# Output rows added by GpSimd and value biases added to the values, in a four-layer attention kernel on eight cores

## Chip, cores and metric

One Trainium2 chip, eight cores. Each core computes four of the 32 batches with the same weights; nothing is exchanged between cores. The metric is the device time in microseconds of the slowest core, the median of three runs. All data are 32-bit floats.

## What is computed

Four attention layers, one after another, on `x` (32 batches of 64 tokens, 256 wide) and a context of the same shape. Cut to what matters here:

```python
x = L0(x, ctx)                        # attention over channels, 64x64 weights
for a in (1, 2):                      # L1: two cross-attentions, 16 heads of 128
    h = layer_norm(x, ln_a)
    q, k, v = h @ wq + bq, ctx @ wk + bk, ctx @ wv + bv        # k, v get one bias token more
    x = x + softmax(q k / sqrt(128)) v @ wo_a + bo_a
h = layer_norm(x, ln_mlp)
x = x + gelu(h @ w_fc1 + b_fc1) @ w_fc2 + b_fc2
# L2: 32 query heads, 8 key heads of 8 channels
x = ln(softmax(q k) (ctx @ Wv + bv) @ Wo + bo + x) * gamma + beta
# L3: queries x; keys and values of ctx (masked) and of x itself
y = softmax(mask(q k)) ([ctx, x] @ v_w + v_b) @ out_w + out_b + x
out = gelu(rmsnorm(y) @ mlp_w1 + b1) @ mlp_w2 + b2 + x
```

What the change is about are the row biases: `bo_1`, `bo_2`, `b_fc2` (one row of 256 each, added to every token) and the value biases `bv` of L2 and `v_b` of L3 (added to every value).

## The kernel before

There are two phases with a barrier between them. `phase_first` computes L0, L1 with its MLP, and ahead of time those products of L2 and L3 that need the context alone; `phase_last_layers` computes the rest.

The first phase follows one list of steps, `STEPS` (line 33 on), written out by hand; PE goes through it in that order, and ScalarE, VectorE and GpSimd go through lists of their own that end in the same steps (`LATER`). Weights come as a stream of 40 blocks of 512 KB, which SyncE loads in order into six raw buffers (line 277). ScalarE makes the high half of a block (`high`, line 610), GpSimd the low half (`low`, line 319), each three blocks ahead of PE's use; SyncE loads block n once the low half of block n - 6 is made. Every product with such weights is three products of halves, marked fp32r. PE's products of plain fp32 appear as two matmuls each in the trace.

A layer of L1 consists, per group of four heads, of the steps queries, scores, normalize, turn (probabilities are transposed and copied), context and outputs, with keys and values of the next layer between them. The outputs of all groups are summed in one PSUM bank, `o_ps`; at the layer's end (step norm, or add behind the MLP) VectorE adds that bank to the residual `x_res` (line 889) and starts the layer norm; GpSimd computes its rsqrt, ScalarE the normed rows, PE turns them (features).

The row biases get into `o_ps` through PE: step open (line 544) starts the sum with two products of a row of ones and the row's high and low half, and all products of outputs and down go on top (`start=False`, line 411). The halves are made once (step rows, lines 698 and 815). The value biases do not touch the values: since the weights of a softmax sum to one, `bv @ Wo` is a constant row. Step early 3 makes two constants on PE (line 438): `bo + bv @ Wo` of L2 and `v_b @ out_w` of L3, five products of 256 columns; VectorE moves the first into `o_const2` and adds the second to `o_bias` (lines 903, 904). They are added in the second phase by GpSimd (lines 1070 and 1052). The steps early 0 to 2 compute the context's keys and values of L2 and L3; ScalarE moves the values into block-diagonal operands (lines 662 and 669, the latter with the mask as a scale).

SyncE's queue also carries small loads at set places of the stream: the three rows as one row of 768 behind block 4 (line 295), and behind block 18 the `late_loads`, seventeen loads of operands of L2 and L3 (line 298).

In the second phase PE computes per half p of the tokens the latent projections (queries, keys, values of L3, line 1086), preceded by a turn (line 1165) and followed by scores (line 1202); VectorE then takes the maximum of four units (line 1394) and subtracts it (line 1396).

Of the kernel before, what the change touches and what calls it, by code (L numbers as in the profile page):

```python
# [5 lines left out]
F32 = mybir.dt.float32  # L6
# [26 lines left out]
def first_phase_steps():  # L33


    def attention(a, spare):

        s = [("queries", a, 0), ("queries", a, 1), ("scores", a, 0), ("queries", a, 2), ("normalize", a, 0), spare[0], ("turn", a, 0), ("scores", a, 1),
             ("queries", a, 3), ("normalize", a, 1), ("context", a, 0), spare[1], ("turn", a, 1), ("scores", a, 2), spare[2], ("open", a, 0), ("normalize", a, 2), ("context", a, 1),
# [4 lines left out]
    def norm(i, spare, last):  # L44
# [7 lines left out]
    s += norm(1, [("keys", 1, 3), ("values", 1, 0)], [("values", 1, 1), ("early", 0, 3)])  # L52
    s += attention(1, [("values", 1, 2), ("values", 1, 3), None, None, None, None])
    s += norm(2, [("early", 0, 0), ("early", 0, 1)], [("early", 0, 2)])
    return s + [("open", 2, 0), ("up", 0, 0), ("up", 0, 1), ("down", 0, 0), ("down", 0, 1), ("add", 0, 0)]
# [8 lines left out]
                ("normed", 0, 0), ("high", 0, 8), ("keys", 0, 3), ("features", 0, 0), ("high", 0, 9), ("rows", 0, 0), ("high", 0, 10)] + LATER  # L64
# [3 lines left out]
                ("features", 0, 0), ("values", 0, 1), ("values", 0, 2), ("values", 0, 3), ("rows", 0, 0)] + LATER  # L68
# [105 lines left out]
def phase_first(nc, A, G):  # L174
    q_scale = float(K1) ** -0.5
    with Mem(nc, "first", G.psum) as m:
# [18 lines left out]
        one, o_rows = m.sb("one", [1, P]), m.sb("o_rows", [1, 3, D])  # L195
        ones, o_hi, o_lo = m.sb("ones", [1, P], F32R), m.sb("o_hi", [1, 3, D], F32R), m.sb("o_lo", [1, 3, D], F32R)
# [26 lines left out]
        ident_step, v_in, v_apart, v_kept, v_spread_in, one_made, ones_rounded, o_high, o_split, ctx_high, ctx_split = m.sem_list("ident_step v_in v_apart v_kept v_spread_in one_made ones_rounded o_high o_split ctx_high ctx_split")  # L223
# [45 lines left out]
        with nc.Block() as block:  # L269
            @block.sync  # L270
            def _(sp):
                sp.dma_start(G.x_res[:, :, :], A["x_tok"]).then_inc(x_in, 16)
                sp.dma_start(w0[:, :, :], A["w0"]).then_inc(w0_in, 16)
                for n in range(len(STREAM)):
# [19 lines left out]
                    if n == 4:  # L294
                        sp.dma_start(o_rows[:, :, :], A["o_rows"]).then_inc(rows_in, 16)
                    if n == len(BLOCKS) // 2:
                        for dst, src in G.late_loads:
                            sp.dma_start(dst, src).then_inc(G.late_in, 16)

            @block.gpsimd  # L300
            def _(pool):
# [5 lines left out]
                pool.memset(one[:, :], 1.0).then_inc(one_made, 1)  # L307
# [13 lines left out]
                for step in POOL_STEPS:  # L321
# [45 lines left out]
            def _(pe):  # L367
# [29 lines left out]
                def by_tokens(step, x_hi, x_lo, first, parts):  # L397
# [4 lines left out]
                    wait_block(pe, G, n)  # L402
                    for f in parts:
# [132 lines left out]
                def open_outputs(i):  # L536

                    pe.wait_ge(ones_rounded, 1)
                    pe.wait_ge(o_split, 1)
                    pe.wait_ge(t0_dve, PAIRS)  # L540
                    if i:
                        pe.wait_ge(x_added, i)
                    for rows in (o_hi, o_lo):
# [1079 lines left out]
```

## Time and profile before

| | us |
|---|---|
| median of three runs (245.2 to 265.77) | 245.8 |
| the profiled execution | 243.57 |
| its slowest core's span, first to last instruction | 241.9 |
| spans of the eight cores | 238.6 to 241.9 |
| busy in the span: PE, VectorE, ScalarE, GpSimd | 218.4, 145.3, 130.7, 115.4 |

The profile is one execution, shown for its slowest core (core 2). A span leaves out what lies ahead of the first and behind the last instruction, here 1.7 us. PE's clock is granted as a share of 2.4 GHz. Rows of a timeline merge instructions of one line that follow one another; the number in front is the start of the first, the next one the time to the end of the last, and a bracket gives the engine's idle time ahead of it and what ended that.

### The profile page before, as it was taken

What the parts mean: (1) busy time and instruction counts of PE and PEld (TensorE: products, weight loads), DVE (VectorE), ACT (ScalarE), POOL (GpSimd) and SP (SyncE); (2) the same over time, 40 slices, a digit from 0 to 9 for tenths busy, and PEclk for the clock granted to TensorE, in tenths of its full rate; (3) what the DMA queues carried; (4) which work ended last, traced back from release to release, by engine and by line L of the source; (5) the groups of instructions that cost most, each with busy time, mean ns of one, the idle gap of its engine ahead of it and who ended that gap; (6) DMA issues with size and microseconds to landing.
All of it is one profiled execution on the core that took longest, in us unless ns stands there. A gap on an engine that the chain in (4) does not pass through costs nothing. (4 is left out here: it accounts for less than half of the span.)

```text
span 241.9 us, 5216 instructions; the slowest of 8 cores (238.6 to 241.9 us)
## 1 busy us (share of the span) xinstructions
PE 218.4 (90%) x2102; PEld 193.6 (80%) x2102; DVE 145.3 (60%) x292; ACT 130.7 (54%) x245; POOL 115.4 (48%) x84
## 2 busy tenths in 40 slices
PE   7799999989999999999999997998859898676895
PEld 7599787979999998798989996787637586563794
DVE  1699655546773727746787824262595869963261
ACT  2389675567583674566555655784374035521440
POOL 4267999536447259952854657320900277011000
PEclk9999999999999999999999999999997999996599
DMA  6996866498996235552442223000000000000001
GB/s 146 278 334 232 282 200 204 133 285 274 216 230 233 81 89 173 173 176 90 104 159 89 88 89 87 0 3 0 1 0 3 0 3 0 8 3 0 0 3 43
DMA packets 9599, 27.30 MB, mean 113 GB/s; under 512 B 1667, under 2 KB 2917, under 8 KB 9318
## 3 DMA queue, kind: packets, MB, share of 16 engines
q1 hardware_dynamic: 9142, 26.34, 36.8%
q10 hardware_dynamic: 432, 0.61, 0.9%
q8 instruction: 17, 0.28, 0.5%
q14 instruction: 8, 0.07, 0.1%
HBM read 26.67 MB, written 0.28 MB: 111 GB/s over the span
## 5 line engine op out<-in xcount | busy, mean ns | idle before, releaser
L319 POOL TENSOR_TENSOR g_w_lo<-g_w_raw,g_w_hi 128x1024 fp32r<-128x1024 f32 x35 | 83.0, 2389 | 50.5 <-ACT g_w_hi L610 50.5
L610 ACT ACTIVATE g_w_hi<-g_w_raw 128x1024 fp32r<-128x1024 f32 x40 | 41.5, 1061 | 4.2 <-DMA g_w_raw<-in_stream 2.1
L411 PE MATMUL psum<-g_w_hi,first_ot_hi 128*128 128x256 f32 x80 | 23.4, 292 | 0.0
L411 PE MATMUL psum<-g_w_hi,first_ot_lo 128*128 128x256 f32 x80 | 22.6, 282 | 0.0
L411 PE MATMUL psum<-g_w_lo,first_ot_hi 128*128 128x256 f32 x80 | 22.5, 282 | 0.0
L877 DVE SCALAR_TENSOR_TENSOR first_ot_lo<-psum,g_cols,first_ot_hi 128x256 fp32r<-128x256 f32 x32 | 13.4, 476 | 7.7 <-ACT first_ot_hi L729 7.7
L634 ACT ACTIVATE first_q_sb<-psum,g_cols 128x256 f32<-128x256 f32 x32 | 13.2, 474 | 8.9 <-PE psum L381 8.9
L381 PE MATMUL psum<-first_feat_hi,g_w_hi 128*128 128x256 f32 x80 | 16.7, 290 | 0.5 <-ACT first_act_raw L644 0.5
L381 PE MATMUL psum<-first_feat_hi,g_w_lo 128*128 128x256 f32 x80 | 16.0, 281 | 0.0
L381 PE MATMUL psum<-first_feat_lo,g_w_hi 128*128 128x256 f32 x80 | 15.9, 280 | 0.0
L479 PE MATMUL psum<-first_pt,g_values_place 128*128 128x128 f32 x128 | 15.9, 277 | 0.0
L729 ACT ACTIVATE first_ot_hi<-psum,g_cols 128x256 fp32r<-128x256 f32 x32 | 13.1, 484 | 4.9 <-PE psum L479 4.8
L479 PEld LDWEIGHTS psum<-first_pt,g_values_place 128*128 128x128 f32 x128 | 14.9, 192 | 0.8 <-issue 0.7
L809 DVE TENSOR_SCALAR g_keys_place<-psum,g_cols 128x128 f32<-128x128 f32 x32 | 9.0, 344 | 10.8 <-PE psum L381 10.8
L411 PEld LDWEIGHTS psum<-g_w_hi,first_ot_hi 128*128 128x128 f32 x80 | 15.1, 189 | 0.2
L411 PEld LDWEIGHTS psum<-g_w_lo,first_ot_hi 128*128 128x128 f32 x80 | 15.1, 189 | 0.0
L411 PEld LDWEIGHTS psum<-g_w_hi,first_ot_lo 128*128 128x128 f32 x80 | 15.1, 188 | 0.0
L846 DVE TENSOR_TENSOR g_values_place<-psum,first_v_spread 128x512 f32<-128x512 f32 x16 | 11.0, 688 | 6.4 <-PE psum L394 6.3
L381 PEld LDWEIGHTS psum<-first_feat_hi,g_w_hi 128*128 128x128 f32 x80 | 12.3, 188 | 1.5 <-issue 1.0
L394 PE MATMUL psum<-g_w_hi,first_ctx_hi 128*128 128x512 f32 x32 | 13.2, 414 | 0.2 <-DVE g_values_place L846 0.2
L712 ACT ACTIVATE psum<-psum 128x520 f32<-128x520 f32 x8 | 4.7, 588 | 16.0 <-DVE psum L861 16.0
L381 PE MATMUL psum<-first_ctx_hi,g_w_hi 128*128 128x256 f32 x64 | 13.3, 290 | 0.0
(219 smaller groups left out, 552.1 us busy)
## 6 DMA issues: line engine op xcount, KB each, us to landing
g_w_raw<-in_stream SPq DMA_DIRECT2D x40, 512.0 KB, 4.8
first_v_spread<-v_rows SPq DMA_DIRECT2D x2, 1024.0 KB, 6.6
g_wq<-in_wq SPq DMA_DIRECT2D x2, 256.0 KB
g_wo<-in_wo SPq DMA_DIRECT2D x2, 256.0 KB
first_ctx_tok<-in_ctx_tok ACTq DMA_DIRECT2D x1, 256.0 KB, 4.4
g_x_res<-in_x_tok SPq DMA_DIRECT2D x1, 256.0 KB, 4.3
g_ctx_f<-in_ctx_f ACTq DMA_DIRECT2D x1, 256.0 KB, 6.6
first_w<-in_w SPq DMA_DIRECT2D x1, 256.0 KB, 6.4
```

The source lines that it names most:

```text
L319: pool.tensor_tensor(lo, G.w_raw[:, n % RAW_RING, :], hi.bitcast(F32), ALU.subtract).then_inc(G.low_by_pool, 1)
L381: mm = pe.matmul(fill_ps[f % 2][:, i * TOK:(i + 1) * TOK], w, x, start=(t == 0), stop=(t == 3 * KT - 1))
L394: mm = pe.matmul(fill_ps[f % 2], x, w, start=(k == 0 and t == 0), stop=(k == KT - 1 and t == 2))
L411: mm = pe.matmul(o_ps[:, p, :], x, w, start=False, stop=final)
L479: mm = pe.matmul(c_ps[:, h, :, u, :], v_sb[:, g, u, h * K1:(h + 1) * K1], pt[:, n % 2, h, u, :, :].rearrange("p r t -> p (r t)"), start=Tr ...
L610: act.activation(halves(n)[0], G.w_raw[:, n % RAW_RING, :], ACT.Copy).then_inc(G.w_high, 1)
L634: last = act.activation(q_sb[:, n % 2, h, :], fill_ps[f % 2][:, i * TOK:(i + 1) * TOK], ACT.Identity, bias=col(G, "bq", a * H1 + HG * g + h))
L712: act.activation(s_two, s_two, ACT.Exp, scale=q_scale).then_inc(exp_done, 1)
L729: last = act.activation(ot_hi[:, j % 2, h, :], c_ps[:, h, :, :, :].rearrange("p r u t -> p (r u t)"), ACT.Identity, bias=col(G, "bias_v", ...
L809: last = dve.tensor_scalar(turned_batches(k_sb[:, h, :, 0:T])[:, u], fill_ps[f % 2][:, at:at + P].rearrange("p (r t) -> p r t", t=T), col( ...
L846: dve.tensor_tensor(v_sb[:, n, p, :], fill_ps[f % 2], v_spread[:, n * HG * K1:(n + 1) * HG * K1], ALU.add).then_inc(fill_moved[f % 2], 1)
L877: last = dve.scalar_tensor_tensor(ot_lo[:, j % 2, h, :], c_ps[:, h, :, :, :].rearrange("p r u t -> p (r u t)"), col(G, "bias_v", a * H1 + ...
```

## The change

- The row biases no longer go through PE: the steps open and rows are gone, and the first product of outputs 0 and of down 0 starts `o_ps` itself. The three rows are spread over all partitions by a load (128x768), and GpSimd adds row i to all of `x_res` between two low halves, at the steps context (0, 2), context (1, 1) and up (0, 0). VectorE's addition at a layer's end waits for that (`x_opened`).
- The value biases are added to the values: step early 3 is gone. VectorE moves the values of L2 and L3 in place of ScalarE and adds a spread row of biases; the second phase adds the row in the value projection of x by one more product with a row of ones. `o_const2` is loaded as `bo`, `o_bias` stays `out_b`.
- The loads: behind block 21 two loads copy the value biases' columns into DRAM element by element, and one spreads the output rows; behind block 25 SyncE waits for the columns and issues two loads that spread them.

```diff
@@ first_phase_steps, the lists of steps @@
-  ... ("scores", a, 2), spare[2], ("open", a, 0), ("normalize", a, 2), ("context", a, 1),
+  ... ("scores", a, 2), spare[2], ("normalize", a, 2), ("context", a, 1),
...
-    s += norm(1, [("keys", 1, 3), ("values", 1, 0)], [("values", 1, 1), ("early", 0, 3)])
+    s += norm(1, [("keys", 1, 3), ("values", 1, 0)], [("values", 1, 1)])
...
-    return s + [("open", 2, 0), ("up", 0, 0), ("up", 0, 1), ("down", 0, 0), ("down", 0, 1), ("add", 0, 0)]
+    return s + [("up", 0, 0), ("up", 0, 1), ("down", 0, 0), ("down", 0, 1), ("add", 0, 0)]
@@ sync, in the loop over the stream @@
-                    if n == 4:
-                        sp.dma_start(o_rows[:, :, :], A["o_rows"]).then_inc(rows_in, 16)
+                    if n == len(BLOCKS) // 2 + 3:
+                        for at, name, count in ((0, "v2", 1), (P, "v3", KT)):
+                            first = COLS[name][0]
+                            sp.dma_start(G.turned_cols[at:at + count * P].rearrange("(c p) -> p c", p=P), A["cols"][:, first:first + count], allow_slow_non_contiguous=True).then_inc(value_cols_kept, 16)
+                        sp.dma_start(o_rows[:, :, :].rearrange("p n d -> p (n d)"), A["o_rows"].rearrange("o n d -> (o n d)").partition_broadcast(P)).then_inc(rows_in, 16)
...
+                    if n == len(BLOCKS) // 2 + 7:
+                        sp.wait_ge(value_cols_kept, 32)
+                        sp.dma_start(G.v2_row[:, :], G.turned_cols[0:P].partition_broadcast(P)).then_inc(value_rows_in, 16)
+                        sp.dma_start(G.v3_row[:, :], G.turned_cols[P:P + D].partition_broadcast(P)).then_inc(value_rows_in, 16)
@@ gpsimd, in the loop over steps, behind low() @@
+                    if step in (("context", 0, 2), ("context", 1, 1), ("up", 0, 0)):
+                        i = LAYERS if step[0] == "up" else step[1]
+                        pool.wait_ge(rows_in, 16)
+                        pool.wait_ge(xn_done, PAIRS * (i + 1))
+                        pool.tensor_tensor(G.x_res[:, :, :], G.x_res[:, :, :], o_rows[:, i, :].unsqueeze(1).to_broadcast([P, PAIRS, D]), ALU.add).then_inc(x_opened, 1)
@@ tensor, by_tokens @@
+                    if step[2] == 0:
+                        pe.wait_ge(x_added, step[1] if step[0] == "outputs" else LAYERS)
...
-                                mm = pe.matmul(o_ps[:, p, :], x, w, start=False, stop=final)
+                                mm = pe.matmul(o_ps[:, p, :], x, w, start=(step[2] == 0 and first + f == 0 and p == 0 and t == 0), stop=final)
@@ tensor, early @@
-                        elif step[2] == 3 and u == 0:
-                            pe.wait_ge(cols_in, 16)
-                            products = [(out[:, 0:D], [(one[:, :], G.layer2.o_row[0:1, :])] + [(col(G, "v2", 0).to_broadcast([P, P]), G.layer2.wo[:, c, :]) for c in range(2)])]
-                        elif step[2] == 3:
-                            products = [(out[:, 0:D], [(col(G, "v3", c).to_broadcast([P, P]), G.layer3.wo[:, c, :]) for c in range(2)])]
@@ tensor, open_outputs (removed) @@
-                    for rows in (o_hi, o_lo):
-                        pe.matmul(o_ps, ones[:, :], rows[:, i, :].unsqueeze(1).to_broadcast([1, PAIRS, D]), start=(rows is o_hi), stop=False)
@@ vector, at norm and add @@
+                        dve.wait_ge(x_opened, n if kind == "norm" else LAYERS + 1)
                         dve.tensor_tensor(G.x_res[:, :, :], o_ps, G.x_res[:, :, :], ALU.add).then_inc(x_added, 1)
@@ vector, early 1 and 2 (ScalarE's four and four copies of these values are removed) @@
+                                if n == 2:
+                                    last = dve.tensor_tensor(G.v3_bd[0:T, u, b, :, 0:4:3, :], out[0:T, b * D:(b + 1) * D].rearrange("p (h e d) -> p h e d", e=2, d=16),
+                                                             G.v3_row[0:T, :].rearrange("p (h e d) -> p h e d", e=2, d=16), ALU.add)
...
@@ phase_last_layers, tensor, latent_projections @@
-                    accumulate(v_ps[p], [(x[:, k, :], w.wv[:, k, :]) for k in range(KT)]).then_inc(v_psum, 1)
+                    accumulate(v_ps[p], [(one[:, :], G.v3_row[0:1, :])] + [(x[:, k, :], w.wv[:, k, :]) for k in range(KT)]).then_inc(v_psum, 1)
@@ build @@
-        G.late_loads = layer2.loads + layer3.loads
+        G.late_loads = layer2.loads + layer3.loads + [(G.o_const2[:, :], A["bo2"].partition_broadcast(P))]
```

How PE's queue changes at the end of the values of layer 1, ahead of the queries of layer 1 (values at the line that reads `first_ctx`, queries at the one that reads `first_feat`). Before:

```order
L394 MATMUL psum<-g_w_hi,first_ctx_hi 128x512
L394 MATMUL psum<-g_w_lo,first_ctx_hi 128x512
L394 MATMUL psum<-g_w_hi,first_ctx_lo 128x512
L438 MATMUL psum<-g_o_row,first_one 128x256
L438 MATMUL psum<-g_wo,g_cols 128x256 x4
L381 MATMUL psum<-first_feat_hi,g_w_hi 128x256 x2
L381 MATMUL psum<-first_feat_hi,g_w_lo 128x256 x2
```

After:

```order
L404 MATMUL psum<-g_w_hi,first_ctx_hi 128x512
L404 MATMUL psum<-g_w_lo,first_ctx_hi 128x512
L404 MATMUL psum<-g_w_hi,first_ctx_lo 128x512
L391 MATMUL psum<-first_feat_hi,g_w_hi 128x256 x2
L391 MATMUL psum<-first_feat_hi,g_w_lo 128x256 x2
```

Two rows, five products, are gone, and the queries stand right behind the values. PE's queue in the second phase, at the first latent projections (weights `g_wq`, `g_wk`, `g_wv`; line 1165 or 1152 is the turn of the next half). Before:

```order
L1086 MATMUL psum<-g_wo,last_ot 128x256 x2
L1086 MATMUL psum<-last_feat_f,g_wq 128x128 x4
L1086 MATMUL psum<-last_feat_f,g_wk 128x128 x4
L1086 MATMUL psum<-g_wv,last_feat_f 128x256 x2
L1165 MATMUL psum<-g_ident,last_ln_out 128x128 x2
L1202 MATMUL psum<-g_keys_place,last_q_bd 128x128 x16
```

After:

```order
L1073 MATMUL psum<-g_wo,last_ot 128x256 x2
L1073 MATMUL psum<-last_feat_f,g_wq 128x128 x4
L1073 MATMUL psum<-last_feat_f,g_wk 128x128 x4
L1073 MATMUL psum<-g_v_row,last_one 128x256
L1073 MATMUL psum<-g_wv,last_feat_f 128x256 x2
L1152 MATMUL psum<-g_ident,last_ln_out 128x128 x2
L1190 MATMUL psum<-g_keys_place,last_q_bd 128x128 x16
```

One product with `last_one` stands ahead of the two with `g_wv`; the second half's projections get another. GpSimd's queue from the layer norm of L1's first attention to that of its second (line 319 or 324 is a low half). Before:

```order
L343 TENSOR_TENSOR first_x_minus_shift<-first_x_minus_mean,first_x_rstd 128x2
L319 TENSOR_TENSOR g_w_lo<-g_w_raw,g_w_hi 128x1024 x16
L338 TENSOR_SCALAR first_x_rstd<-first_x_mv 128x2
L340 TENSOR_TENSOR first_x_rstd<-first_x_rstd,g_minus_half 128x2
L343 TENSOR_TENSOR first_x_minus_shift<-first_x_minus_mean,first_x_rstd 128x2
```

After:

```order
L353 TENSOR_TENSOR first_x_minus_shift<-first_x_minus_mean,first_x_rstd 128x2
L324 TENSOR_TENSOR g_w_lo<-g_w_raw,g_w_hi 128x1024 x13
L338 TENSOR_TENSOR g_x_res<-g_x_res,first_o_rows 128x512
L324 TENSOR_TENSOR g_w_lo<-g_w_raw,g_w_hi 128x1024 x3
L348 TENSOR_SCALAR first_x_rstd<-first_x_mv 128x2
L350 TENSOR_TENSOR first_x_rstd<-first_x_rstd,g_minus_half 128x2
L353 TENSOR_TENSOR first_x_minus_shift<-first_x_minus_mean,first_x_rstd 128x2
```

The first addition of a row stands behind the thirteenth low half of this stretch, with three low halves and the layer norm's three operations behind it.

## Rows read from the trace of the kernel before

**Rows 1.** Busy time by stretch: us, then PE, PEld, DVE, ACT, POOL, PEclk, DMA
```profile
90.00:147.00 57.00, 57.00 (x502) 51.78 (x501) 37.09 (x80) 32.39 (x61) 37.32 (x23) 1.00 0.41 122
168.40:225.00 56.60, 43.41 (x648) 33.63 (x648) 40.11 (x61) 22.95 (x40) 18.36 (x21) 0.92 0.01 2
```

**Rows 2.** Timeline of PE, opening layer 0's sum: start us, us, line
```profile
67.64 0.49 PE L544 MATMUL psum<-first_o_hi,first_ones 1*128 1x512 f32 x1
68.30 0.38 PE L479 MATMUL psum<-first_pt,g_values_place 128*128 128x128 f32 x1
```

**Rows 3.** Timeline of PE, then VectorE, around the constants
```profile
99.54 0.69 PE L438 MATMUL psum<-g_o_row,first_one 1*128 1x256 f32 x2
101.90 0.49 PE L381 MATMUL psum<-first_feat_hi,g_w_hi 128*128 128x256 f32 x2
98.06 0.76 DVE L918 TENSOR_TENSOR first_feat_lo<-psum,first_feat_hi 128x256 fp32r<-128x256 f32 x2
```

**Rows 4.** Timeline of PE, then VectorE, opening layer 1's sum
```profile
125.54 0.49 PE L544 MATMUL psum<-first_o_hi,first_ones 1*128 1x512 f32 x1
126.20 0.49 PE L479 MATMUL psum<-first_pt,g_values_place 128*128 128x128 f32 x2
124.85 0.69 DVE L885 COPY first_pt<-psum 64x512 f32<-64x512 f32 x1
```

**Rows 5.** Timeline of PE, opening the MLP's sum and the up block
```profile
154.33 0.50 PE L544 MATMUL psum<-first_o_hi,first_ones 1*128 1x512 f32 x1
154.99 0.50 PE L381 MATMUL psum<-first_feat_hi,g_w_hi 128*128 128x256 f32 x2
158.57 0.48 PE L381 MATMUL psum<-first_feat_hi,g_w_hi 128*128 128x256 f32 x2 [0.48 <-ACT first_act_raw L644]
```

**Rows 6.** Timeline of ScalarE, then VectorE, in the same stretch
```profile
151.28 1.02 ACT L747 ACTIVATE first_feat_hi<-psum,g_cols 128x256 fp32r<-128x256 f32 x2
154.49 0.83 ACT L669 ACTIVATE g_keys_place<-psum,g_keep 64x256 f32<-64x256 f32 x2 [0.90 <-issue]
156.29 1.28 ACT L644 ACT_TABLE_LOAD   x1
158.46 0.55 DVE L853 CAST first_ot_hi<-first_act_raw 128x512 fp32r<-128x512 f32 x1 [5.24 <-ACT first_act_raw L644]
```

**Rows 7.** Timeline of PE, then VectorE, at the first latent projections
```profile
195.95 1.03 PE L1086 MATMUL psum<-g_wv,last_feat_f 128*128 128x256 f32 x4
196.95 0.44 PE L1165 MATMUL psum<-g_ident,last_ln_out 128*128 128x128 f32 x2
196.48 0.41 DVE L1424 TENSOR_SCALAR last_ln_out<-g_x_res,last_ln_mv,last_ln_rstd 128x256 f32<-128x256 f32 x1
198.56 1.23 DVE L1394 TENSOR_REDUCE last_rmax<-psum 128x8 f32<-128x1024 f32 x1 [0.72 <-PE psum L1202]
```

**Rows 8.** Timeline of GpSimd from 72 to 93 us
```profile
72.25 4.74 POOL L319 TENSOR_TENSOR g_w_lo<-g_w_raw,g_w_hi 128x1024 fp32r<-128x1024 f32 x2 [1.63 <-ACT g_w_hi L610]
82.88 2.38 POOL L319 TENSOR_TENSOR g_w_lo<-g_w_raw,g_w_hi 128x1024 fp32r<-128x1024 f32 x1 [5.89 <-ACT g_w_hi L610]
88.22 4.76 POOL L319 TENSOR_TENSOR g_w_lo<-g_w_raw,g_w_hi 128x1024 fp32r<-128x1024 f32 x2 [2.96 <-ACT g_w_hi L610]
```

**Rows 9.** Issue and landing of block 21; DMA from 58.6 to 62.5; shortest landing
```profile
64.92 3.01 SPq L277 DMA_DIRECT2D g_w_raw<-in_stream  x1
DMA to landing us min/median/max: 10.3/10.3/10.3
DMA packets 1160, 1.15 MB, mean 295 GB/s; under 512 B 613, under 2 KB 687, under 8 KB 1160
out<-g_x_res SPq DMA_DIRECT2D x2, 128.0 KB, 1.7
```

**Rows 10.** Span and clock of the slowest and the quickest core
```profile
core 2: 241.9 us, clock 0.972
core 6: 238.6 us, clock 0.993
```

More of the change, by code:

```diff
@@ L38, in attention @@
         s = [("queries", a, 0), ("queries", a, 1), ("scores", a, 0), ("queries", a, 2), ("normalize", a, 0), spare[0], ("turn", a, 0), ("scores", a, 1),
[L39 removed]
+             ("queries", a, 3), ("normalize", a, 1), ("context", a, 0), spare[1], ("turn", a, 1), ("scores", a, 2), spare[2], ("normalize", a, 2), ("context", a, 1),
              ("outputs", a, 0), spare[3], ("turn", a, 2), ("scores", a, 3), ("normalize", a, 3), ("begin", a, 1), ("context", a, 2), ("outputs", a, 1), spare[4],
@@ L63 @@
                 ("high", 0, 3), ("l0_turn", 0, 0), ("l0_turn", 0, 1), ("high", 0, 4), ("keys", 0, 2), ("high", 0, 5), ("high", 0, 6), ("high", 0, 7),
-                ("normed", 0, 0), ("high", 0, 8), ("keys", 0, 3), ("features", 0, 0), ("high", 0, 9), ("rows", 0, 0), ("high", 0, 10)] + LATER
+                ("normed", 0, 0), ("high", 0, 8), ("keys", 0, 3), ("features", 0, 0), ("high", 0, 9), ("high", 0, 10)] + LATER
 VECTOR_STEPS = [("l0_weights", 0, 0), ("l0_mix", 0, 0), ("l0_mix", 0, 1), ("split", 0, 0), ("low", 0, 0), ("l0_scores", 0, 0), ("l0_scores", 0, 1),
@@ L648, in move_early @@
                 def move_early(step):
-                    for u in range(2):
+                    for u in range(2 if step[2] == 0 else 1):
                         f = FILL[step, u]
@@ L655, in move_early @@
                             last = act.activation(G.k3[:, :, u, :, 0, :], out[:, 0:TOK].rearrange("p (r b t) -> p r b t", r=PAIRS, b=2), ACT.Identity, bias=col(G, "k3", u))
[L656 removed]
+                        else:
                             last = act.activation(k2_sb[:, :], out[:, 0:TOK], ACT.Identity, bias=col(G, "k2", 0))
[L658 to L670 removed]
                         last.then_inc(fill_moved[f % 2], 1)
@@ L676, in _ @@
                 act.dma_start(G.cols[:, :], A["cols"]).then_inc(cols_in, 16)
-                act.wait_ge(one_made, 1)
-                act.activation(ones[:, :], one[:, :], ACT.Copy).then_inc(ones_rounded, 1)
                 act.wait_ge(ctxf_in, 16)
@@ L703, in _ @@
                             high(NBLOCK[step] + AHEAD)
-                    if kind == "early" and n < 3:
+                    if kind == "early" and n < 2:
                         move_early(step)
@@ L901, in _ @@
                         dve.tensor_scalar(x_minus_mean[:, :], x_mv[:, :, 0], -1.0, None, ALU.mult).then_inc(x_means_turned, 1)
-                    if step == ("early", 0, 3):
-                        for u, move in enumerate((lambda out: dve.tensor_copy(G.o_const2[:, :], out),
-                                                  lambda out: dve.tensor_tensor(G.layer3.o_bias[:, :], out, G.layer3.o_bias[:, :], ALU.add))):
+                    if kind == "early" and n:
+                        dve.wait_ge(early_zero, 1)
+                        dve.wait_ge(value_rows_in, 32)
+                        for u in range(2 - n, 2):
                             f = FILL[step, u]
+                            out = fill_ps[f % 2]
                             dve.wait_ge(fill_psum, f + 1)
-                            move(fill_ps[f % 2][:, 0:D]).then_inc(fill_moved[f % 2], 1)
+                            for b in range(2):
+                                if n == 2:
+                                    last = dve.tensor_tensor(G.v3_bd[0:T, u, b, :, 0:4:3, :], out[0:T, b * D:(b + 1) * D].rearrange("p (h e d) -> p h e d", e=2, d=16),
+                                                             G.v3_row[0:T, :].rearrange("p (h e d) -> p h e d", e=2, d=16), ALU.add)
+                                else:
+                                    for half in range(2):
+                                        values, biases = (t.rearrange("p (n q u d) -> p n q u d", q=2, u=2, d=8)[:, :, :, half, :]
+                                                          for t in (out[T * b:T * b + T, 0:P], G.v2_row[T * b:T * b + T, :]))
+                                        last = dve.tensor_tensor(
+                                            G.v2_bd[T * half:T * half + T, b, :, :, :].rearrange("p r h (q x) -> p (r h) q x", x=16)[:, :, 0:4:3, 8 * half:8 * half + 8],
+                                            values, biases, ALU.add)
+                            last.then_inc(fill_moved[f % 2], 1)
                     if kind == "features":
```

42 lines of the change are left out of this document (8 added, 34 removed).

## Prediction

> **What bounds the kernel now.** The page's first line has PE busy for 218.4 of 241.9 us, but that is an average over stages, so I read the busy time by stretch next [rows 1]: from 90 to 147 us PE is busy for 57.00 of 57.00 us at full clock while VectorE, ScalarE and GpSimd are each busy for at most 37.3; from 168.4 to 225 us (the last two layers) it is 43.4 of 56.6, at a mean clock of 0.92. So there are two regimes. The first phase, up to the barrier at 168.4, goes at the pace of PE: whatever stands in its queue is paid. The last layers are a chain through several engines, and only what lies on that chain is paid. The chain of waits helps for the second only: it ends at the barrier. For the first phase I therefore read PE's timeline around each place where the change takes products out, and looked there for a wait that would take their place.
>
> **What is removed from PE.** Each price is start to start, from the first product that goes to the first that stays, since matmuls overlap.
> - Opening the output sum of layer 0: from 67.64 to 68.30, 0.66 us for two products of 512 columns [rows 2]. The context products that follow read copies of turned probabilities made well before; PE goes straight on. Gain 0.66.
> - The constants, step early 3 (five fp32 products of 256 columns, ten matmuls in the trace): from 99.54 to 101.90, 2.36 us [rows 3]. What follows are the queries of layer 1. They need the features' low halves, finished on VectorE at 98.82 [rows 3], and a PSUM bank that VectorE empties of the values just before; the constants waited for that same bank. Both come from PE's own earlier work and move with it, so the queries can start where the constants did. Gain 2.36.
> - Opening the sum of layer 1: 125.54 to 126.20, again 0.66 [rows 4]. Here a wait is close: the context products need the copy that VectorE starts at 124.85 and ends at 125.54. PE gets there at the same moment, so it will wait for a hand-over of about a tenth. Gain 0.55 to 0.66; I take 0.6.
> - Opening the MLP's sum: 154.33 to 154.99, 0.66 [rows 5]. The features that the up block reads were ready by 153.22, where VectorE's idle time of 5.24 us before 158.46 begins [rows 6]. Gain 0.66.
>
> **A stall that goes with it.** At 158.57 PE has idled 0.48 us for ScalarE's first Gelu [rows 5]. ScalarE was late because the last value copies stood in its queue: two ended at 155.32, behind them a weight's high half, then from 156.29 the load of the Gelu table, 1.28, and only then the Gelu [rows 6]. The change moves these copies to VectorE, so the high half (156.29 - 155.32, 1.0) and the table load can follow the features, which end near 152.3 [rows 6], and be over at about 154.6; the up block's first half ends some 1.6 us after its new start at 154.33, so ScalarE then waits for PE, and not the other way. Bounds 0 and 0.5; I take 0.5, as nothing else is named behind that wait. What is late next is PE itself. VectorE takes over eight copies in idle time: two of the large ones took ScalarE 0.83, and VectorE idles 5.24 us there [rows 6].
>
> The sum for the first phase: 0.66 + 2.36 + 0.6 + 0.66 + 0.5 = 4.8 us.
>
> **What is added to PE.** Each of the two value projections of the last layer gets a product with one row of weights, 256 columns, fp32. The two fp32 products of that width beside it take 195.95 to 196.95, so 0.50 each [rows 7]; I take that. The first lies on the path: behind it come the turn of the second half's latents at 196.95 and the first half's scores, and VectorE's maximum at 198.56 waits for these [rows 7]. The other input of that turn, VectorE's output, ends at 196.89, no later than PE, so nothing hides the product. The second I don't count: from 198.56 VectorE has two units of maximum (1.23 each) and subtraction to work through before it needs the scores that PE then makes later. Bounds: 0 if VectorE were later than I read it, 1.0 if both count. Cost 0.5.
>
> **What is added elsewhere.** GpSimd gets three additions of 128x512. A low half, twice as wide, takes 2.37 us [rows 8], so by width they take 1.2 us each. The first stands where GpSimd gets at 76.99 (72.25 + 4.74) and then idles 5.89 us until ScalarE's next high half; the later two stand where PE needs nothing of it for several us. So they cost nothing as long as the rows are there. If that cover were gone, a low half late by 1.2 us would still come before PE uses it, as low halves run three blocks ahead. VectorE's three waits for these additions come at the end of each layer, long after them. The waits of PE for the sums' emptying are met a layer earlier.
>
> The loads: SyncE's queue gets the value columns (128 and 256 single elements into DRAM) and the output rows spread over partitions (384 KB), behind block 21; behind block 25 a wait for the columns and two spread rows (192 KB together), and the late loads get 127 KB more. Block 21 was issued at 64.92 and landed 10.3 us later, at 75.2, because the late loads stood ahead of it [rows 9]. In that backlog 295 GB/s go through [rows 9], so 127 KB and 384 KB add 0.4 and 1.3. For the single elements the nearest row is the same stretch, 58.6 to 62.5, with the masks in it: 1160 packets, 613 of them under 512 B, in 3.9 us [rows 9]; at that rate 384 packets take 1.3 us. From below it is nothing. From above, were each of the 16 DMA engines to finish an element before the next, with the 1.7 us that the shortest DMA needs to land [rows 9], 24 elements each would take 41 us. I take 1.3, the row with many packets in flight. Then the rows land at about 75.2 + 0.4 + 1.3 + 1.3 = 78.2, and GpSimd's first addition ends near 79.5, ahead of 82.88. Block 22 lands some 3 us later too; it is split only behind the pair of low halves at 88.22 [rows 8].
>
> The Trainium skill, DMA: Bandwidth & Descriptors, under Rules for kernel authors, says that a transfer whose last dimension is not contiguous becomes one descriptor per element and should be rearranged. It speaks against these column loads; no row of this trace has such a load, and what it would do here is the late-rows case below.
>
> **The sum.** 4.8 - 0.5 = 4.3 us. The profiled execution took 243.57 us (span 241.9 and 1.7 around it) and would take 239.3. The median of the three runs is 245.8, 2.2 above it; the same 4.3 off gives 241.5, my forecast. Its own range goes from 3.3 (no stall saved and both products paid) to 4.9 (the product hidden): 240.9 to 242.5.
>
> **Rivals.**
> - Other waits take part of the room. For: once the constants are gone PE comes 3 us earlier to layer 1, where GpSimd has just made two low halves back to back (4.76 us) [rows 8] and VectorE's copy ends exactly when PE wants it [rows 4]. Against: the stretch table shows GpSimd at 37.3 of 57 us, so it can follow. Half of the 4.8 lost: 245.8 - 2.4 + 0.5 = 243.9.
> - The clock. The slowest core's granted clock is 0.972 and its span 241.9, another has 0.993 and 238.6 [rows 10]; the low stretches lie in the last layers, which now begin 5 us earlier. If they fall so that the slowest core keeps its full clock, up to 3.3 us more go: 245.8 - 4.3 - 3.3 = 238.2. Against: eight cores, of which the slowest counts, and it can as well go the other way.
> - The rows come late (slower). Place: GpSimd's first addition stands in order ahead of low halves 19 to 21 and of the layer norm's steps, which follow the last of them at once. Its idle time up to these is 5.89 + 2.96 = 8.85 us [rows 8], less the addition's 1.2; so the rows may land until about 76.99 + 7.6 = 84.6. From there each us is paid; 4.3 more (88.9) eat the gain, 9.2 more (93.8) make it slower by over 2%. With the 41 us bound they would land at 118: 33 us lost, 241.5 + 33 = 275. For: a kind of load that no row shows. Against: 613 small packets went through in 3.9 us among others.
> - It doesn't do what it says: PE's queue is not the path, and removing products only lengthens idle time elsewhere: 245.8 + 0.5 = 246.3. Against: 57.00 of 57.00.
>
> **Chances.** Forecast 0.54 (0.12 of it past 2%, for terms a little larger than taken), other waits 0.16, a kinder clock 0.20, late rows 0.06, no effect 0.04. A measurement of this kernel tells about 2%, 4.9 us, from no change, so past 240.9 is faster: 0.12 + 0.20 = 0.32; slower 0.06; within 2% the rest, 0.62. The range 239.0 to 244.4 holds the forecast, the waits case and half of the clock's: 0.8.
>
> **What would show it.** Right: the queries of layer 1 right behind the values on PE, no idle time for a Gelu at the up block, the barrier near 163.5 instead of 168.4, VectorE's first latent maximum 0.5 later from the barrier than now, GpSimd's first addition near 78. Wrong: idle time on PE ahead of the layer-1 queries or contexts, or ahead of the keys and values around 90 us with GpSimd waiting for the output rows; a barrier later than 165; a last phase longer by more than 1 us at the same clock.

## The result, and the profile after

The changed kernel takes 248.38 us (median of 18 runs) against 245.69 for the kernel before on the same chip: 1.0097 of its time, 95% interval 1.0063 to 1.0131. Ratios here leave out the executions in a second, slower state (six of the changed kernel's 18 by the rule used), so this one is smaller than that of the two medians, 1.011. It is 1% slower, clear of the noise; I had forecast 241.5, with 239.0 to 244.4 as the range.

The spans and granted clocks of the eight cores come first: they do not move together.

```profile
core 0: 241.9 us, clock 0.965
core 1: 244.9 us, clock 0.965
core 2: 245.4 us, clock 0.972
core 3: 235.9 us, clock 0.986
core 4: 237.8 us, clock 0.978
core 5: 242.9 us, clock 0.972
core 6: 238.5 us, clock 0.971
core 7: 241.6 us, clock 0.986
```

Before, the spans went from 238.6 to 241.9 [rows 10]. Now cores 3, 4 and 6 are at 235.9 to 238.5, where the forecast wanted them, and the other five are late. The next view tells them apart: GpSimd's timeline on core 2, the slowest, and on core 3, the quickest (start us, us, line, ..., idle time before and its releaser).

```profile
core 2 of [0, 1, 2, 3, 4, 5, 6, 7], span 245.4 us
...
93.43 1.28 POOL L338 TENSOR_TENSOR g_x_res<-g_x_res,first_o_rows 128x512 f32<-128x512 f32 x1 [16.29 <-DMA first_o_rows<-in_o_rows]
94.67 7.04 POOL L324 TENSOR_TENSOR g_w_lo<-g_w_raw,g_w_hi 128x1024 fp32r<-128x1024 f32 x3
...
core 3 of [0, 1, 2, 3, 4, 5, 6, 7], span 235.9 us
...
79.30 1.28 POOL L338 TENSOR_TENSOR g_x_res<-g_x_res,first_o_rows 128x512 f32<-128x512 f32 x1 [3.51 <-DMA first_o_rows<-in_o_rows]
```

On core 2 GpSimd waits 16.29 us for the output rows, and low halves 19 to 21, which started at 82.88 and 88.22 before [rows 8], come from 94.67 on, back to back. On core 3 the addition starts at 79.30, about where I had put it ("near 78"). The addition takes 1.28, for the 1.2 estimated. What PE does meanwhile on core 2, and its clock there (second fence: stretch, its length, busy times, granted clock as the third number from the end):

```profile
92.03 0.39 PE L423 MATMUL psum<-g_w_hi,first_ot_hi 128*128 128x256 f32 x1 [3.87 <-issue]
...
97.13 0.77 PE L391 MATMUL psum<-first_ctx_hi,g_w_hi 128*128 128x256 f32 x2 [1.36 <-issue]
```

```profile
93.40:96.80 3.40, 2.36 (x12) 2.07 (x10) 0.96 (x2) 1.06 (x1) 3.37 (x2) 0.50 0.80 283
96.80:100.20 3.40, 3.07 (x14) 3.10 (x15) 2.55 (x5) 0.13 (x2) 3.40 (x3) 0.50 0.60 180
```

The second gap ends with low half 19 (94.67 + 2.37 = 97.04). The first one, 3.87 us, has no releaser: it lies in the middle of an output step whose block was split long before. Behind it PE has half its clock (0.50, which is 1.2 GHz) from 93.4 to 100.2. PE is busy for 2.36 + 3.07 = 5.43 us of that, and half of it, 2.7, is lost. Together 3.87 + 1.36 + 2.7 = 7.9, which is nearly the 8.1 between core 2 and core 3 in the table below.

The loads themselves (us from issue to landing, the page's list of issues):

```profile
first_o_rows<-in_o_rows SPq DMA_DIRECT2D x1, 384.0 KB, 21.6
...
turned_cols<-in_cols SPq DMA_DIRECT2D x1, 0.5 KB, 16.6
turned_cols<-in_cols SPq DMA_DIRECT2D x1, 1.0 KB, 19.5
```

Half a kilobyte of single elements takes 16.6 us, 1 KB 19.5, and the rows behind them 21.6; block 21 had taken 10.3 [rows 9].

One clean measure runs through the rest. Early on PE waits 0.82 us for VectorE's first probabilities, on every core of every kernel here; from the product behind that wait (53.76 before, 54.67 after, on core 2) to the first product behind the barrier (168.47, 173.46) is the rest of the first phase. Before it is 114.6 to 114.7 on all eight cores. After:

| core | 0 | 1 | 2 | 3 | 4 | 5 | 6 | 7 |
|---|---|---|---|---|---|---|---|---|
| first addition starts at | 87.5 | 90.8 | 93.4 | 79.3 | 78.0 | 90.1 | 79.5 | 89.6 |
| wait to barrier, us | 114.1 | 115.9 | 118.8 | 110.7 | 110.6 | 115.9 | 110.3 | 114.5 |

Where the rows were there by 79.5 the phase is 4.0 to 4.4 us shorter, of the 4.8 forecast; where they were not, nearly all of the gain is gone (cores 0 and 7), or more than it.

### The profile page after: what moved, and what is told of

Same layout as the page of the kernel before. It is cut to its first block and busy times, and to the rows that moved or that the text cites. A ratio compares the mean times of both kernels' runs of the same rounds, so it can differ in the third digit from the quotient of the medians.

```text
span 245.4 us, 5192 instructions; the slowest of 8 cores (235.9 to 245.4 us)
## 1 busy us (share of the span) xinstructions
PE 215.5 (88%) x2090; PEld 192.4 (78%) x2090; DVE 150.4 (61%) x297; ACT 127.5 (52%) x235; POOL 119.0 (48%) x86
## 5 line engine op out<-in xcount | busy, mean ns | idle before, releaser
L423 PE MATMUL psum<-g_w_hi,first_ot_hi 128*128 128x256 f32 x80 | 23.9, 299 | 3.9 <-issue 3.9
L391 PE MATMUL psum<-first_feat_hi,g_w_hi 128*128 128x256 f32 x80 | 16.6, 288 | 0.0
L391 PE MATMUL psum<-first_ctx_hi,g_w_hi 128*128 128x256 f32 x64 | 14.2, 304 | 2.0 <-issue 1.4
L486 PEld LDWEIGHTS psum<-first_pt,g_values_place 128*128 128x128 f32 x128 | 14.9, 192 | 0.3 <-issue 0.3
L391 PE MATMUL psum<-first_ctx_hi,g_w_lo 128*128 128x256 f32 x64 | 13.2, 289 | 0.0
## 6 DMA issues: line engine op xcount, KB each, us to landing
first_o_rows<-in_o_rows SPq DMA_DIRECT2D x1, 384.0 KB, 21.6
```

The source lines that it names most:

```text
L391: mm = pe.matmul(fill_ps[f % 2][:, i * TOK:(i + 1) * TOK], w, x, start=(t == 0), stop=(t == 3 * KT - 1))
L423: mm = pe.matmul(o_ps[:, p, :], x, w, start=(step[2] == 0 and first + f == 0 and p == 0 and t == 0), stop=final)
L486: mm = pe.matmul(c_ps[:, h, :, u, :], v_sb[:, g, u, h * K1:(h + 1) * K1], pt[:, n % 2, h, u, :, :].rearrange("p r t -> p (r t)"), start=Tr ...
```

## Experiments

Theory 1: the 384 single elements delay what is queued behind them. Theory 2: the added bytes do. Theory 3: the cost is elsewhere. Ratios are to the kernel before on the same chip, with 95% intervals.

**No single elements.** The host hands the biases over as one contiguous row, too.

```diff
-  for at, name, count in ((0, "v2", 1), (P, "v3", KT)):
-      sp.dma_start(G.turned_cols[...], A["cols"][:, first:first + count], ...)
-  sp.dma_start(G.v2_row[:, :], G.turned_cols[0:P].partition_broadcast(P))
+  sp.dma_start(G.v2_row[:, :], A["value_rows"][0:P].partition_broadcast(P))
+  "value_rows": np.concatenate([twice(l2("bv")), l3("kv_b")[1::2]]),
```

> The value biases come as one contiguous row of an input, spread over partitions behind block 25; no single elements are loaded, all else is as in the changed kernel. Theory 1 (the single-element loads delay what is queued behind them): the output rows land near 78 on every core, GpSimd's idle time before its first addition falls from 16.3 to 2 us, PE's two gaps (3.87 and 1.36 us) and the 6.9 us at half clock near 93 go; time 240 to 242, ratio to the kernel before 0.98. Theory 2 (the 384 KB of rows and the 127 KB more of late loads are too many bytes in that backlog): the rows still land after 87 on some cores, time about 248. Theory 3 (the cost is elsewhere, in the K=1 products or VectorE's copies): the rows land early and the time still is about 248.

Measured: 241.17 us, 0.986 (0.9784 to 0.9936). The timelines of GpSimd and of PE on core 2, at the addition, at the wait of 0.82 and at the barrier:

```profile
77.82 1.28 POOL L334 TENSOR_TENSOR g_x_res<-g_x_res,first_o_rows 128x512 f32<-128x512 f32 x1 [1.25 <-DMA first_o_rows<-in_o_rows]
```

```profile
54.09 0.66 PE L466 MATMUL psum<-g_ident,first_prob 128*128 128x128 f32 x4 [0.82 <-DVE first_prob L840]
...
109.82 0.47 PE L400 MATMUL psum<-g_w_hi,first_ctx_hi 128*128 128x512 f32 x1 [0.75 <-ACT first_q_sb L625]
...
164.54 0.63 PE L1075 MATMUL psum<-g_ident,g_x_res 128*128 128x128 f32 x4 [1.05 <-PEq L268]
```

The rows keep their 384 KB and their place, and the addition starts at 77.82. From wait to barrier it is 164.54 - 54.09 = 110.45 here and within 0.11 of that on every core, some 4.27 less than before (4.2 to 4.4 by core). Theories 2 and 3 fall as causes of the loss. (The middle row is a new wait; see below.) The same kernel, measured again beside the last versions below:

> The kernel with the contiguous row of biases once more, with more rounds beside the other versions on one chip: 0.986 of the kernel before, between 0.982 and 0.989. From the first queries to the barrier 111.2 us on every core, 4.27 less than in the kernel before, and the last phase 0.85 longer: 3.4 less in all.

Measured: 241.62 us, 0.9865 (0.9821 to 0.9909), as expected.

**Rows ahead of the elements.** Only the order of the two loads behind block 21 is swapped.

```diff
+  sp.dma_start(o_rows[...], ...)
   for at, name, count in ((0, "v2", 1), (P, "v3", KT)):
       ...
-  sp.dma_start(o_rows[...], ...)
```

> The output rows are issued ahead of the single elements, both still behind block 21. Theory 1: the rows land within 2 to 3 us of block 21 (76 to 84) and GpSimd's addition starts there; blocks 22 to 24 still land near 95 and hold ScalarE some 5 us, which costs little as their products come after 104; time 241 to 244. Theory 2: the rows land as late as before, after 87; time about 248. If the element writes also slow what is already in flight ahead of them (block 20 landed 5 us late, block 21 8 us late), the rows land at 85 to 88 and the time is 244 to 247.

Measured: 246.52 us, 1.0052 (1.0007 to 1.0096). On core 1 the rows landed at 91.4, on the other seven at 74.6 to 80.6, so order helps them. Yet core 3, with its rows at 80.6, has a PE gap of 3.63 us without a releaser and a span of 245.2. My 241 to 244 was wrong: something else than the rows holds PE. On core 1, with its rows late, PE stands 4.43 us ahead of the product that needs low half 19; that is the hold in GpSimd's queue by itself.

**The addition later in GpSimd's order.**

```diff
-  if step in (("context", 0, 2), ("context", 1, 1), ("up", 0, 0)):
+  if step in (("outputs", 0, 3), ("context", 1, 1), ("up", 0, 0)):
```

> GpSimd's first addition stands behind low half 21 (at the last output block of layer 0) and not ahead of low half 19; the loads are as in the changed kernel. If the loss is the hold in GpSimd's queue: low halves 19 to 21 are on time, PE's gaps near 90 go although the rows still land at 87 to 93; time 240 to 243. If it is the late blocks 22 to 24, or the transfers themselves: gaps stay, time 246 to 248.

Measured: 249.32 us, 1.009 (1.0041 to 1.0138): no gain. GpSimd, then PE, on core 4, and VectorE on core 0:

```profile
82.62 2.37 POOL L324 TENSOR_TENSOR g_w_lo<-g_w_raw,g_w_hi 128x1024 fp32r<-128x1024 f32 x1 [5.79 <-ACT g_w_hi L605]
87.98 4.64 POOL L324 TENSOR_TENSOR g_w_lo<-g_w_raw,g_w_hi 128x1024 fp32r<-128x1024 f32 x2 [2.98 <-ACT g_w_hi L605]
94.79 1.28 POOL L338 TENSOR_TENSOR g_x_res<-g_x_res,first_o_rows 128x512 f32<-128x512 f32 x1 [2.17 <-DMA first_o_rows<-in_o_rows]
```

```profile
87.58 0.28 PE L423 MATMUL psum<-g_w_hi,first_ot_lo 128*128 128x256 f32 x1
94.77 0.58 PE L423 MATMUL psum<-g_w_hi,first_ot_hi 128*128 128x256 f32 x1 [6.91 <-issue]
```

```profile
94.91 0.69 DVE L863 TENSOR_TENSOR g_x_res<-psum,g_x_res 128x512 f32<-128x512 f32 x1 [6.86 <-POOL g_x_res L338]
```

The low halves are on time again, and PE stands for 6.91 us all the same, inside a step, with no releaser in the trace. So the hold in GpSimd's queue isn't the only one. Nor does this edit take away the wait for the rows: it moves it to VectorE's addition at the end of the layer, which stands 6.2 to 6.9 us for GpSimd on cores 0, 2 and 5. On these three PE has no such stop, and the phase from wait to barrier still takes 113.3 to 114.3 us, and not 110.4.

**The elements alone.** The kernel before, with the two loads added behind block 21.

```diff
+  if n == len(BLOCKS) // 2 + 3:
+      for at, name, count in ((0, "v2", 1), (P, "v3", KT)):
+          sp.dma_start(G.turned_cols[...], A["cols"][:, first:first + count], ...)
```

> The kernel before with the two single-element loads (128 and 256 elements into DRAM) added behind block 21; nothing reads them or waits for them. Theory 1: block 22, which landed 11 us after block 21's issue in the kernel before, lands 10 to 15 us later than there, blocks 20 and 21 some us later too on some cores; since block 22 is split only near 88, the time is 0 to 4 us more than before. Theory 2: block 22 lands at most 2 us later and the time is that of before.

Measured: 246.45 us, 1.0061 (1.0024 to 1.0098). Nobody waits for these loads, and still core 7 (span 245.7) shows this on PE, and this of the DMA queues from 70 to 89 and from 89.5 to 92.5 (queue, packets, MB, share of 16 engines):

```profile
92.02 0.28 PE L415 MATMUL psum<-g_w_hi,first_ot_hi 128*128 128x256 f32 x1 [2.58 <-issue]
```

```profile
q1 hardware_dynamic: 996, 1.95, 83.0%
...
q1 hardware_dynamic: 244, 0.87, 80.2%
q8 instruction: 1, 0.02, 1.9%
```

Instructions have DMA queues of their own. One of the two, q8, carries 17 packets of 16 KB over the span; PE has 2102 products in that span, 124 to a packet. In the kernel before, a packet comes at 73.7 to 77.1 on all eight cores and the next at 88.1 to 89.3; here, on core 7, none comes between 69 and 89.7. This is the second hold. In five of the runs PE stops, on 18 cores in all, behind the same product of its program (the 709th in the trace, the 708th in this run), in the middle of a step, and goes on 1.05 to 1.51 us after the end of a q8 packet. In the kernel before, that packet has landed 10 to 13 us ahead of this product. In the changed kernel it is the gap of 3.87 on core 2; cores 0, 1 and 7 have one of 1.81, 1.98 and 0.89. Low half 19 holds PE there for 1.36, 3.40 and 0.89 on cores 2, 5 and 7. That the packet carries PE's own instructions is read from these times and places; a second place comes with the run from ScalarE's queue, below.

**The elements by themselves.** The same loads in the kernel before, behind the last block, where the queue is empty.

```diff
+  if n == len(STREAM) - 1:
+      for at, name, count in ((0, "v2", 1), (P, "v3", KT)):
+          ...
```

> The kernel before with the two single-element loads behind the last block of the stream (issued near 146), where nothing else is queued; nothing reads them, and SyncE waits for them once, at the end of the first phase. It measures what they cost by themselves. If each element has a price of its own, the second load lands 10 us or more after its issue with the DMA engines busy and almost no bytes moved; if they are slow only in the backlog, both land within 3 us. Time that of before in the second case, and in the first too as long as they land by 165, unless PE's own instructions (a DMA queue of their own, one piece near 161) come late: then a gap on PE of 1 to 5 us there.

Measured in one profile (its time is not compared): issue to landing on core 0, then the DMA queue from 150 to 156 there.

```profile
turned_cols<-in_cols SPq DMA_DIRECT2D x1, 0.5 KB, 6.4
turned_cols<-in_cols SPq DMA_DIRECT2D x1, 1.0 KB, 9.7
```

```profile
q1 hardware_dynamic: 105, 0.00, 0.9%
```

Issued at 145.15, all 384 had landed at 155.45: 10.3 us, with the DMA engines 0.9% busy. It is neither bytes nor busy time; it comes to 27 ns an element on average. On cores 1, 2 and 6 it took 14.1 to 14.9 us, and there even the last block, issued 0.4 us ahead of the elements, needed 8.7 to 11.6 us to land, and not 3.3 as on core 0: what is already on its way is slowed too, on these three. The gap on PE that I thought possible near 161 didn't come.

**Into SBUF.** As the last, into one row of SBUF, as three loads.

```diff
-  G.turned_cols = nc.dram_tensor("turned_cols", (P + D,), F32).ap()
+  G.turned_cols = m.sb("turned_cols", [1, P + D])
```

> As the run with the elements behind the last block (128 and 256 elements took 10.3 to 14.9 us from the first issue there), but the three columns go into one row of SBUF and not into DRAM; three loads of 128 elements. If writing single elements to DRAM is the price, all three land within 4 us of the first issue; if the count of elements is, the last lands 10 to 15 us after the first issue again. Time that of before.

Measured on core 0:

```profile
g_turned_cols<-in_cols SPq DMA_DIRECT2D x3, 0.5 KB, 3.2
```

Issued from 147.48, the last landed at 151.65: 4.2 us for the same 384 elements (4.2 to 4.6 on the eight cores), 1.8 of it issuing. The block ahead of them landed in 3.2 to 4.3 us on all eight. With the next run, which changes the source, this puts the price on writing single elements to DRAM.

**From SBUF.** The changed kernel; the elements' source is the copy in SBUF.

```diff
-  ... A["cols"][:, first:first + count] ...
+  ... G.cols[:, first:first + count] ...
```

> The changed kernel with the columns read from the copy that already lies in SBUF, still 384 single elements written to DRAM behind block 21. If reading single elements from DRAM is what takes the time, the elements pass quickly, the rows land near 78 and the time is 240 to 242. If it is the count of elements or the writing of single elements, nothing changes: rows at 87 to 93 on some cores, time 247 to 249.

Measured: 250.09 us, 1.0194 (1.0138 to 1.0251). The second alternative: reading was not the price.

**From ScalarE's queue.**

```diff
+  if step == ("turn", 0, 0):
+      for at, name, count in ((0, "v2", 1), (P, "v3", KT)):
+          act.dma_start(G.turned_cols[...], ...)
```

> The changed kernel with the two single-element loads issued by ScalarE at about the same time (64 to 67 us) and not by SyncE; the output rows stay behind block 21 on SyncE. If the delay is one of order in SyncE's queue, the rows land near 78, blocks 22 to 24 near 82, PE's instruction pieces come at 76 and 88, and the time is 240 to 242. If the elements hold the DMA engines that all queues share, rows and blocks are as late as in the changed kernel, PE's gap without a releaser stays on some cores, and the time is 246 to 249.

Measured: 249.43 us, 1.0193 (1.0164 to 1.0223). ScalarE got there at 54 to 56, ten us earlier than I meant, so this isn't a swap of the queue alone. But with nothing of it in SyncE's queue the rows still land at 88.1 to 94.0 on all eight cores, and on core 3 no q8 packet comes between 54 and 75, where the kernel before has two. PE on core 6:

```profile
79.35 0.69 PE L467 MATMUL psum<-g_ident,first_prob 128*128 128x128 f32 x2 [4.46 <-issue]
```

On all eight cores PE stops like that, for 0.92 to 4.46 us, behind the 588th product, and goes on 1.31 to 1.56 us after the end of an earlier q8 packet. From the 588th to the 709th product are 121, about one packet's share. With the earlier packet late, PE stops one packet's share earlier, as it should if the packets hold its program. The delay passes from queue to queue. The Trainium skill (DMA: Bandwidth & Descriptors, Issuing engines are not separate DMA queues) says that DMAs run on the same 16 engines whoever starts them; this run agrees.

**The elements later.** Behind block 26, the spread rows of biases behind block 32; the output rows stay behind block 21.

```diff
-  if n == len(BLOCKS) // 2 + 3:
+  if n == len(BLOCKS) // 2 + 8:
       for at, name, count in ((0, "v2", 1), (P, "v3", KT)):
           ...
-  if n == len(BLOCKS) // 2 + 7:
+  if n == len(BLOCKS) // 2 + 14:
       sp.wait_ge(value_cols_kept, 32)
```

> The changed kernel with only the place of its loads changed: the output rows stay behind block 21, the single elements go behind block 26 (near 91), the spread rows of biases behind block 32. If the elements hurt because of what is due while they pass (rows, low halves' blocks, the piece of PE's instructions due near 76 and 88), the loss goes: rows near 78, elements from 91 to 106, no gap of PE without a releaser near 90; time 241 to 242, as the contiguous kernel. If they hurt wherever they stand: blocks 27 to 30 and the piece of instructions due near 106 come late, PE has gaps of 2 to 5 us between 100 and 125, time 245 to 249.

Measured: 241.93 us, 0.9889 (0.9858 to 0.992): the loss is gone, in five of six executions, with only the place changed. The margin is thin: on core 0 the DMA queues from 92 to 112 show

```profile
q1 hardware_dynamic: 822, 1.49, 89.9%
```

and no q8 packet, where the contiguous kernel has one; it came at 112 on all cores. PE had a gap for it on none. An estimate says by how little: at 121 products a packet it would be needed behind the 951st, and the next product starts 2.2 us or more after it landed, where a stopped PE needed up to 1.56. The profiled execution was the slowest of the six, 245.66: its core 5 lost 3.09 us at 104, waiting for ScalarE, which had itself stood 4.16 us with no releaser named but "remote", and 6.8 us of half clock came behind it. What held ScalarE stays open.

**Without the product of one row.**

```diff
-  accumulate(v_ps[p], [(one[:, :], G.v3_row[0:1, :])] + [(x[:, k, :], w.wv[:, k, :]) ...])
+  accumulate(v_ps[p], [(x[:, k, :], w.wv[:, k, :]) ...])
```

> The kernel with the contiguous row of biases, without the product of one row in the two value projections of the last layer (the value bias of the last layer's latents is left out there). It prices that product: I predicted 0.5 on the path and the second one hidden. The barrier to the first latent maximum on VectorE is 0.5 us shorter than with it and the time 0.5 less (240.7 against 241.2 of the contiguous one); if both products count 1.0 less, if neither does, no difference.

The kernel leaves out the bias of the last layer's latent values here. Measured: 240.41 us, 0.9794 (0.9748 to 0.984), against 0.986 with it; the intervals overlap, so the traces have to size it. VectorE in the contiguous kernel, on core 5, at its third latent maximum:

```profile
200.58 1.23 DVE L1378 TENSOR_REDUCE last_rmax<-psum 128x8 f32<-128x1024 f32 x1 [0.30 <-PE psum L1186]
```

On cores at full clock up to there, the first latent maximum starts 29.1 us behind the barrier with the products, and 28.5 without them and in the kernel before: 0.64 more. This wait of 0.30 ahead of the third is new, and the third is 1.0 later. Both products are on the path in part. That suggested the last version:

**The bias added by GpSimd.** ScalarE moves the last layer's values without their bias, GpSimd adds it in SBUF, PE's contexts wait for that.

```diff
+  def add_value_bias(p):
+      pool.wait_ge(v3_moved, p + 1)
+      for b in range(2):
+          values = G.v3_bd[T:P, p, b, :, 0:4:3, :]
+          pool.tensor_tensor(values, values, G.v3_row[T:P, :]..., ALU.add).then_inc(v3_added, 1)
...
   latents(1)
+  add_value_bias(0)
   low(len(BLOCKS) + 2)
   low(len(BLOCKS) + 3)
+  add_value_bias(1)
```

> The kernel with the contiguous row of biases; the product of one row in the last layer's value projections is replaced by additions on GpSimd to the values that ScalarE has moved (four of 64x256, in GpSimd's idle time from 196 to 212). The last phase took 73.3 to 73.4 without the product and 74.1 to 74.2 with it on cores with 13.7 us at half clock, so the products cost about 0.85 and this should be 0.3 to 0.4% faster than the contiguous kernel of the same call: about 240.3 against 241.2. Rival: GpSimd's additions or PE's wait for them take their place, no difference.

Measured: 239.80 us, 0.9799 (0.9773 to 0.9825), against 0.9865 for the contiguous kernel beside it. The last phase on core 2, from the barrier to the end, in three kernels (this one, the contiguous one, the kernel before), each at a mean clock of 0.91:

```profile
164.18:237.35 73.17, 56.94 (x744) 46.97 (x744) 45.73 (x71) 27.52 (x48) 21.14 (x25) 0.91 0.02 5
```

```profile
164.54:238.64 74.10, 58.23 (x748) 47.60 (x748) 45.85 (x71) 27.63 (x48) 18.32 (x21) 0.91 0.02 5
```

```profile
168.47:241.91 73.44, 57.10 (x744) 47.08 (x744) 45.76 (x71) 27.55 (x48) 18.32 (x21) 0.91 0.02 5
```

The products cost 0.66 (74.10 - 73.44) to 0.93 (74.10 - 73.17). GpSimd's additions take 0.7 each, beside other work. This version beats both kernels, by 2.0% the one before. The medians of this version and of the contiguous one are 1.8 us apart; what the products leave of that is not explained.

## Why the prediction was wrong, step by step

- **The step that failed** is the term for the loads: "For the single elements the nearest row is the same stretch ... at that rate 384 packets take 1.3 us", hence rows at 78.2. Of the 613 small packets of that row 512 are the masks, 256 B each, on their way into SBUF; into SBUF 384 single elements did take no more than 4.2, but these go to DRAM, 10.3 to 14.9 us at a quiet time, and 16.6 and 19.5 from issue to landing behind block 21. The upper bound of 41 held, and I took the wrong end: the row was near in count and time, and not in destination. The Trainium skill (DMA: Bandwidth & Descriptors, Specifications) says that a transfer under 512 B makes the DMA engine read, modify and write; the runs show the price at a DRAM destination (10.3 against 4.2 us, all packets being of 4 B) and not its mechanism.
- **The late rows**, to which I gave 0.06, came on five cores of eight. Its place was right, and rows up to 81.1, inside the bound of 84.6, cost nothing (core 1 of the contiguous kernel). Where this hold acts alone, on core 5 here and on core 1 of the run with the rows first, the bound gives a loss of 5.4 and 6.8 us, and the phase is 5.5 and 6.5 longer than 110.4. That is near by luck: PE idles only 3.40 and 4.43, and most of the rest is half clock, which the bound left out. And the mechanism is half of the story: the same elements delay PE's instructions. That hold was in none of my cases. The kernel before with the elements alone loses 0.6% by it, with nobody waiting for any data of theirs.
- **The clock** was only in my list as a gift. The gaps can bring half clock behind them: 6.8 us on core 2, 2.7 lost. They need not: gaps of 2.01 and 2.58 in the kernel with the elements alone (cores 3 and 7) brought none. The gift came too: core 2's last phase took 71.94 us at a mean clock of 0.95, for 73.44 at 0.91 before, so that its span shows less than its loss.
- **Removed from PE**: near in sum, 4.27 for 4.8. By the starts of the products in the contiguous kernel against before (cores 0, 2 and 4, which agree within 0.05): the opening of layer 0 gave 0.87 for 0.66, the constants 2.34 for 2.36, the opening of layer 1 0.46 for 0.6, that of the MLP 0.65 for 0.66, the Gelu stall 0.70 for 0.5. Against them stands a new wait of 0.75, the row at 109.82: with the constants gone PE is early at the values of layer 1, and ScalarE, which empties the bank, stands behind an exponential that waits for VectorE's scores. That is the rival "other waits take part of the room", at a third of the price that I gave it.
- **Added to PE**: 0.66 to 0.93 for 0.5. I had the second product hidden behind VectorE; it isn't: VectorE waits a new 0.30 for the scores behind it. The first costs 0.64. Inside the bounds of 0 and 1.0.
- **GpSimd's additions** (1.28 for 1.2) and VectorE's copies cost nothing where the loads are in time: right, as the contiguous kernel's 110.4 on all eight cores shows, with additions from 76.0 to 81.1.
- Without the elements, 4.27 - 0.8 = 3.5 of the 4.3 was there: 245.8 - 3.5 = 242.3 for my 241.5, and the contiguous kernel's 0.986 of 245.7 is 242.3.

## What to carry to other kernels

Before a strided load goes into a backlog, ask for each end whether it is SBUF or DRAM: a row of many small packets prices only loads with the same destination. A wait that nothing releases, in the middle of a step and always behind the same instruction, may be a late piece of the program: look at the instruction queue's packets before blaming data, and keep slow transfers out of the stretch where one is due. Where spans differ from core to core, read the cores against each other first; here three short spans beside five long ones told that the sum was nearly right and a landing was not.

## What the chip showed that I had not expected

- 384 elements written to DRAM one by one take 10.3 us in an empty queue, with the DMA engines 0.9% busy, and 4.2 us into SBUF. On three cores a 512 KB block issued just ahead of them landed in 8.7 to 11.6 us and not in 3.3.
- While they pass, less moves in all: with the elements alone the eight cores moved 1.4 to 2.5 MB each in the 19 us from 70 to 89, where the cores of the kernel before moved 2.1 to 3.4 (core 7: 1.95 for 3.39).
- PE's program comes, as read from 26 stops at two places, in pieces of 16 KB by DMA, some 121 products each. Pieces that came at 86 to 93 us, where the kernel before has them at 74 to 77, stopped PE for up to 7.7 us; one some 7 us late (112 for 105, with the elements behind block 26) did not stop it.
